# Routing stage of a fused transformer kernel: three buffers in place of two for the rows that are dispatched

### Which function is being tuned?

```python
def _L1_attn_ref(x, w_qkv, w_out):              # 16 heads of 8
    qkv = (x @ w_qkv.T).reshape(B, T, 3, H, hd)
    ...
    q = _apply_rope(q, cos, sin); k = _apply_rope(k, cos, sin)
    q_feat = jax.nn.elu(q * scale) + 1.0
    k_feat = jax.nn.elu(k) + 1.0
    kv = jnp.einsum('bhtd,bhtv->bhdv', k_feat, v)
    denom = jnp.maximum(jnp.einsum('bhtd,bhd->bht', q_feat, k_sum), 1e-06)
    out = jnp.einsum('bhtd,bhdv->bhtv', q_feat, kv) / denom[..., None]
    return out @ w_out.T

def _L1_ffn_ref(x, Wr, br, W1, b1, W2, b2):     # E = 16 experts, TOP_K = 2
    probs = jax.nn.softmax(xt @ Wr + br, axis=-1)
    w, idx = jax.lax.top_k(probs, TOP_K)
    w = w / jnp.clip(jnp.sum(w, axis=-1, keepdims=True), 1e-09)
    comb = comb.at[jnp.arange(T)[:, None], idx].add(w)
    h = jax.nn.gelu(jnp.einsum('td,edh->teh', xt, W1) + b1, approximate=False)
    o = jnp.einsum('teh,eho->teo', h, W2) + b2
    return xt + jnp.einsum('teo,te->to', o, comb)

x = x + _L0_attn_ref(_layernorm(x), ...)        # softmax attention
x = x + _L0_ffn_ref(_layernorm(x), ...)         # recurrence with gates
x = x + _L1_attn_ref(_layernorm(x), ...)
x = x + _L1_ffn_ref(_layernorm(x), ...)
```

### Which lines change?

A constant STORED = 3 is added, and `pay`, `pos` and `sent` have STORED members where they had PAIR = 2. Batch b uses member b % 3. ACT, DVE and POOL wait, before they write a member, for the transfers of batch b-3; the raise of the row numbers becomes STORED * TOP * TT, and one more iota fills the third buffer before the loop. The order of the instructions on each engine is as it was.

```diff
+STORED = 3
-        pay = [tmp(f"pay_{r}", [P, TOP, TT, ROW]) for r in range(PAIR)]
+        pay = [tmp(f"pay_{r}", [P, TOP, TT, ROW]) for r in range(STORED)]
-        pos = [tmp(f"pos_{r}", [P, TT, TOP], U32) for r in range(PAIR)]
+        pos = [tmp(f"pos_{r}", [P, TT, TOP], U32) for r in range(STORED)]
-        sent = [sig(f"sent{q}", 16 * TT * TOP) for q in range(PAIR)]
+        sent = [sig(f"sent{q}", 16 * TT * TOP) for q in range(STORED)]
...
-            for r in range(PAIR):
+            for r in range(STORED):
                 pool.iota(pay[r][:, :, :, D + 1].bitcast(I32), ...
...
-            def scatter(q, i, k):
+            def scatter(b, i, k):
+                q = b % STORED
                 pool.indirect_dma_start(out=disp, ... ap=pos[q][:, i, k:k + 1] ..., in_=pay[q][:, k, i, :] ...).then_inc(sent[q].sem, 16)
...
-                    if ids_up.due(b - PAIR, 1):
-                        pool.wait_ge(ids_up.sem, ids_up.at(b - PAIR))
+                    if ids_up.due(b - STORED, 1):
+                        pool.wait_ge(ids_up.sem, ids_up.at(b - STORED))
...
-                if active(n, 4 + PAIR) and active(n, 4):
+                if active(n, 4 + STORED) and active(n, 4):
                     b = n - 4
-                    pool.wait_ge(sent[b % PAIR].sem, sent[b % PAIR].at(b // PAIR - 1))
+                    q = b % STORED
+                    pool.wait_ge(sent[q].sem, sent[q].at(b // STORED - 1))
                     steady(pool, t)
-                    pool.tensor_scalar(pay[r][...], pay[r][...], float(PAIR * TOP * TT), None, ALU.add)\
+                    pool.tensor_scalar(pay[q][...], pay[q][...], float(STORED * TOP * TT), None, ALU.add)\
...
# DVE, weights of the rows
-                    if b >= PAIR:
-                        dve.wait_ge(sent[b % PAIR].sem, sent[b % PAIR].at(b // PAIR - 1))
-                    dve.tensor_tensor(pay[o][:, :, :, D], odds[:, :, :],
+                    if b >= STORED:
+                        dve.wait_ge(sent[b % STORED].sem, sent[b % STORED].at(b // STORED - 1))
+                    dve.tensor_tensor(pay[b % STORED][:, :, :, D], odds[:, :, :],
...
# ACT, the rows
-                    if b >= PAIR:
-                        act.wait_ge(sent[b % PAIR].sem, sent[b % PAIR].at(b // PAIR - 1))
-                    if res.due(b - PAIR):
-                        act.wait_ge(res.sem, res.at(b - PAIR))
+                    if b >= STORED:
+                        act.wait_ge(sent[b % STORED].sem, sent[b % STORED].at(b // STORED - 1))
+                    if res.due(b - STORED):
+                        act.wait_ge(res.sem, res.at(b - STORED))
                     for i in range(TT):
-                        act.activation(pay[o][:, :, i, 0:D], ...
+                        act.activation(pay[b % STORED][:, :, i, 0:D], ...
...
# PE
-                    turn(p_tb, pay[r][:, 0, :, :]).then_inc(x4T_p.sem, 1)
+                    turn(p_tb, pay[b % STORED][:, 0, :, :]).then_inc(x4T_p.sem, 1)
...
# SP, before the experts' reads
-        for q in range(PAIR):
-            sp.wait_ge(t["sent"][q].sem, t["sent"][q].at(B // PAIR - 1))
+        for q in range(STORED):
+            sp.wait_ge(t["sent"][q].sem, t["sent"][q].at((B - 1 - q) // STORED))
```

More of the change, by code:

```diff
@@ L1138, in iteration @@
                     pool.wait_ge(pos_s.sem, pos_s.at(b))
-                    if ids_up.due(b - PAIR, 1):
-                        pool.wait_ge(ids_up.sem, ids_up.at(b - PAIR))
+                    if ids_up.due(b - STORED, 1):
+                        pool.wait_ge(ids_up.sem, ids_up.at(b - STORED))
                     steady(pool, t)
-                    scatter(o, 0, 0)
+                    scatter(n - 5, 0, 0)
                 root_power(n, r)
                 if active(n, 5):
-                    scatter(o, 0, 1)
+                    scatter(n - 5, 0, 1)
                 if active(n, 5):
-                    scatter(o, 1, 0)
-                if active(n, 4 + PAIR) and active(n, 4):
+                    scatter(n - 5, 1, 0)
+                if active(n, 4 + STORED) and active(n, 4):
                     b = n - 4
-                    pool.wait_ge(sent[b % PAIR].sem, sent[b % PAIR].at(b // PAIR - 1))
+                    q = b % STORED
+                    pool.wait_ge(sent[q].sem, sent[q].at(b // STORED - 1))
                     steady(pool, t)
-                    pool.tensor_scalar(pay[r][:, :, :, D + 1].bitcast(I32), pay[r][:, :, :, D + 1].bitcast(I32), float(PAIR * TOP * TT), None, ALU.add)\
+                    pool.tensor_scalar(pay[q][:, :, :, D + 1].bitcast(I32), pay[q][:, :, :, D + 1].bitcast(I32), float(STORED * TOP * TT), None, ALU.add)\
                         .then_inc(ids_up.sem, 1)
                 if active(n, 5):
-                    scatter(o, 1, 1)
+                    scatter(n - 5, 1, 1)
             pipeline(pool, iteration, 5)
@@ L1320, in iteration @@
                     with nc.allow_low_precision(reason="one term of each sum is not zero, and it is a whole number"):
-                        dve.tensor_reduce(pos[o][:, :, :], mine[:, :, :, :], AX.X, ALU.add).then_inc(pos_s.sem, 1)
+                        dve.tensor_reduce(pos[b % STORED][:, :, :], mine[:, :, :, :], AX.X, ALU.add).then_inc(pos_s.sem, 1)
                 if active(n, 5):
                     b = n - 5
-                    dve.tensor_tensor(X[:, bass.ds(2 * b, 2), :], X[:, bass.ds(2 * b, 2), :], pay[o][:, 0, :, 0:D], ALU.add).then_inc(res.sem, 1)
+                    dve.tensor_tensor(X[:, bass.ds(2 * b, 2), :], X[:, bass.ds(2 * b, 2), :], pay[b % STORED][:, 0, :, 0:D], ALU.add).then_inc(res.sem, 1)
                 if active(n, 3):
@@ L1362, in iteration @@
                     if at(b, 0):
-                        act.wait_ge(s2.sem, 4)
+                        act.wait_ge(s2.sem, PAIR + STORED)
                     act.activation(KVones[o][:, :, 0:D], p_qkv[:, :].rearrange("p (i c) -> p i c", i=TT)[:, :, 2 * D:3 * D], ACT.Copy)\
@@ L1409, in iteration @@
                     act.wait_ge(nw.sem, nw.at(b + 3))
-                    if b >= PAIR:
-                        act.wait_ge(sent[b % PAIR].sem, sent[b % PAIR].at(b // PAIR - 1))
-                    if res.due(b - PAIR):
-                        act.wait_ge(res.sem, res.at(b - PAIR))
+                    if b >= STORED:
+                        act.wait_ge(sent[b % STORED].sem, sent[b % STORED].at(b // STORED - 1))
+                    if res.due(b - STORED):
+                        act.wait_ge(res.sem, res.at(b - STORED))
                     for i in range(TT):
-                        act.activation(pay[o][:, :, i, 0:D], X[:, bass.ds(2 * b + i, 1), :].broadcast_to([P, TOP, D]), ACT.Identity,
+                        act.activation(pay[b % STORED][:, :, i, 0:D], X[:, bass.ds(2 * b + i, 1), :].broadcast_to([P, TOP, D]), ACT.Identity,
                                        bias=root[r][:, 2, TT + i:TT + i + 1], scale=root[r][:, 0, TT + i:TT + i + 1]).then_inc(nm4.sem, 1)
```

### What does the profiler show before the change?

One profiled execution on the slowest core, in us unless ns is written; L12 is line 12 of the kernel. 1 busy time (PEld: TensorE's weight loads), 2 busy tenths in 40 slices (PEclk: granted clock), 3 DMA queues, 4 the chain that ended last, 5 costly groups with the idle time before them and its releaser, 6 DMA issues.

```text
span 621.9 us, 14283 instructions
## 1 busy us (share of the span) xinstructions
PE 500.3 (80%) x4164; PEld 336.5 (54%) x4164; DVE 408.5 (66%) x1038; ACT 345.3 (56%) x733; POOL 369.7 (59%) x637
## 2 busy tenths in 40 slices
PE   4767899999999999988868887787644899889900
PEld 4523455555555555444645565555433799888800
DVE  6767868788788888852347988887746255444206
ACT  2026757777777777667236676665521366555500
POOL 3545767777777777332331577776674177777750
PEclk8769989999999999999899989996855999999955
DMA  3767532433443343200071001110113333333229
GB/s 101 169 164 192 123 102 88 117 95 95 104 104 104 104 98 99 73 4 3 2 227 50 19 32 36 34 33 31 36 35 99 79 84 96 95 93 95 71 70 342
DMA packets 66459, 55.95 MB, mean 90 GB/s; under 512 B 8523, under 2 KB 59872, under 8 KB 66400
## 3 DMA queue, kind: packets, MB, share of 16 engines
q1 hardware_dynamic: 58584, 45.13, 27.4%
q0 software_dynamic: 4608, 8.47, 4.0%
q10 hardware_dynamic: 3208, 1.65, 1.1%
HBM read 30.54 MB, written 25.71 MB: 90 GB/s over the span
## 4 chain that ended last, share of the span: by engine, by line
PE 12%; issue 12%; POOL 9%; DMA 6%; DVE 6%; ACT 3%; SPq 1%; POOLq 1%; DVEq 0%; ACTq 0%
POOL disp L1114 4%; POOL back L1628 3%; PE p_qkv L1758 2%; DMA disp<-pay,pos 2%; DMA back<-XN2T,rows 2%; PE p_tb L1737 2%; DMA own<-back 1%; ACT rl L1406 1%; DMA rows<-disp 1%; PE p_tb L1444 1%; POOL root L1132 1%; DVE mv L1346 1%; PE p_u L1773 1%; PE p_h L1773 1%; PE p_u L1467 1%
## 5 line engine op out<-in xcount | busy, mean ns | idle before, releaser
L456 DVE TENSOR_REDUCE negmax<-p_dve 128x4 f32<-128x1024 f32 x128 | 156.2, 1223 | 47.5 <-PE p_dve L682 46.1
L574 ACT ACTIVATE probs<-p_exp 128x1024 f32<-128x1024 f32 x128 | 130.7, 1021 | 29.9 <-PE p_exp L656 29.4
L1628 POOL DMA_INDIRECT back<-XN2T,rows x80 | 82.4, 1029 | 41.7 <-issue 22.9
L1114 POOL DMA_INDIRECT disp<-pay,pos x64 | 68.8, 1074 | 37.0 <-DVE pos L1321 22.8
L673 PE MATMUL p_out<-probs,V 128*32 128x256 f32 x1024 | 75.6, 390 | 0.0
L656 PE MATMUL p_exp<-QS,KS 64*128 64x256 bf16 x512 | 50.8, 277 | 10.9 <-ACT probs L574 5.8
L682 PE MATMUL p_dve<-KS,QS 61*128 61x256 bf16 x512 | 51.5, 281 | 9.8 <-DVE negmax L456 9.7
L1718 ACT ACTIVATE hid<-p_qkv,own 128x128 f32<-128x128 f32 x160 | 45.7, 368 | 22.5 <-PE p_qkv L1758 21.9
L1758 PE MATMUL p_qkv<-XN2T,own 128*128 128x128 f32 x320 | 43.0, 277 | 2.5 <-ACT XN2T L1708 2.5
L1682 DVE COPY own<-expert 128x578 f32 x80 | 34.9, 478 | 11.7 <-issue 11.5
L1758 PEld LDWEIGHTS p_qkv<-XN2T,own 128*128 128x128 f32 x320 | 38.8, 191 | 3.7 <-ACT XN2T L1708 3.4
(11 more groups left out here) (267 smaller groups left out, 1205.6 us busy)
## 6 DMA issues: line engine op xcount, KB each, us to landing
scratch<-part SPq DMA_DIRECT2D x32, 192.0 KB, 2.1
KS<-scratch SPq DMA_DIRECT2D x32, 192.0 KB, 3.2
QS<-scratch SPq DMA_DIRECT2D x32, 192.0 KB, 4.4
rows<-disp SPq DMA_DIRECT2D x80, 65.0 KB, 1.9
scratch<-part SPq DMA_DIRECT2D x32, 128.0 KB, 1.9
own<-back SPq DMA_DIRECT2D x8, 512.0 KB, 6.7
expert<-in_W_dram SPq DMA_DIRECT2D x1, 2064.0 KB, 8.9
scratch<-part SPq DMA_DIRECT2D x32, 64.0 KB, 1.8
```

The source lines that it names most:

```text
L456: dve.tensor_reduce(negmax[q][:, i, :, 2 * hp:2 * hp + 2], p_dve[buf][:, :].rearrange("p (v w k) -> p v w k", v=HALF, k=S), AX.X, ALU.max, ...
L574: act.activation(probs[s % 4][:, :, :, :].rearrange("p v w q -> p (v w q)"), p_exp[:, :], ACT.Exp)\
L1114: pool.indirect_dma_start(out=disp, out_offset=bass.IndirectOffsetOnAxis(ap=pos[q][:, i, k:k + 1], axis=0), in_=pay[q][:, k, i, :], in_off ...
L1628: pool.indirect_dma_start(out=back, out_offset=bass.IndirectOffsetOnAxis(ap=rows[r][:, h, D + 1:ROW].bitcast(U32), axis=0), in_=y[r][:, h, :],
```

### How long did it take before?

| What | Value |
| --- | --- |
| Median time (3 runs) | 624.8 us |
| Profiled execution, time / span | 624.82 us / 621.9 us |
| Mean granted TensorE clock | 0.91 |
| Busy: PE, DVE, ACT, POOL | 80%, 66%, 56%, 59% |
| Scatters of the routing stage (L1114) | 64, 1074 ns each, first at 349.0, last at 476.1 us |
| Busy between 373.3 and 389.5 us (16.20 us) | PE 12.99, DVE 14.14, ACT 10.73, POOL 12.10 us |
| Granted clock 373.3 to 421 us / 421 to 441.5 / 441.5 to 471.4 | 1.00 / 0.68 / 0.61 |

### What was expected?

The prediction took ACT's exposed wait for scatters as the cost and nearly full POOL as the next limit, about 7.5 us per iteration. Gains of 7 and 2.3 us, about 9 us together, gave 615.8 us, between 611 and 620.5.

### What happened to the run time?

Change in run time: -2.5%.

With three buffers the kernel took 608.2 us (median of 4, 606.3 to 610.0) beside 624.5 us of the kernel before (median of 4, 620.9 to 625.9); the ratio is 0.975, 95% interval 0.970 to 0.980. The changed kernel was timed again against other runs of the kernel before: 610.35 against 622.6 us, ratio 0.980 (0.975 to 0.985). So the change is worth 12 to 16 us. The forecast was 615.8 us, and its lower bound 611.

A forecast was written before the change was run, and what follows sets the result against it.

The forecast's parts named there:

- The main cause of the gain: Routing stage: ACT's wait for the scatters of b-2, 12.8 us over eight places, should vanish with three buffers.
- 7 us from pairs of short and long iterations: Routing loop: a short plus a long iteration falls from 16.64 to about 15.2 us, 1.4 us for some five pairs.
- the floor of 7.5 us: Routing loop: POOL is nearly full, with only a 0.30 us issue gap, so no iteration gets under about 7.5 us.
- Nothing from the late batches: Late routing stage: no separate gain was named; only some five pairs of iterations and the last batch were counted.
- 2.3 us at the end: Last batch: ACT waits 3.92 us, but POOL idles only 2.79 before scatters that gate the experts' reads; 2.3 us gained.
- The sum: Whole routing stage: 7 us from the pairs and 2.3 us at the end, about 9 us gained; clock effects not counted.
- The feared other side: Routing stage: denser iterations bring the low clock earlier, TensorE lengthens ten iterations by over 1 us each: about 627; slower 0.03.
- POOL's own wait: Routing stage, before the ids are raised: this wait for scatters should likewise vanish with three buffers; no separate size given.

### Why the prediction fell short: the cause was right, its price too low

The main cause of the gain is what was named. With two buffers ACT must not write a batch's rows until the scatters of the batch two before have landed, and with three it waits for older ones. With three buffers in place and that one wait put back on ACT, the kernel took 623.9 us, as before (ratio 1.001, 0.998 to 1.005), and ACT stood idle 14.1 us for landings; without the wait it stood idle 0 us and the kernel took 608 to 610 us. The direction was right. The time, 608.2 us, fell under the forecast range of 611 to 620.5.

In what follows the table is the small table of tiles that DVE computes at the stage's end, and "the first profile" and "the second" are two profiled executions of the kernel before.

- *The landing is long, and the buffers have to cover it.* A scatter took 2.3 to 4.4 us from issue to landing, 2.4 in the median, while the instruction itself takes 1.02 us. The Trainium skill (DMA: Bandwidth & Descriptors, section "Anatomy of one DMA") puts a fixed cost of some 2.0 us on this path, most of it the confirmation that the write has landed; the trace's 2.4 us agree, but no run here splits them.
- *7 us from pairs of short and long iterations.* Right in size: over the first ten intervals between batches the gain was 7.5 us against the first profile and 5.5 against the second. The reason given for the floor of 7.5 us, that POOL is nearly full, is not the whole of it. It was read from a gap of 0.30 us said to begin the short iteration; that gap stands at its end (the scatter at 389.18 us), and it began at 381.58 us behind 1.87 us of idle time. With eight buffers, where POOL has 0.75 us to spare in an iteration without a raise, the period stayed at 7.45 us: POOL waits for DVE's places and DVE for POOL's inverse root.
- *Nothing from the late batches.* This step failed. The forecast counted five pairs and the last batch, and so left the four intervals between batches 10 and 14 at nothing, without a reason. They gained 2.8 us (32.73 to 29.93 us) against the first profile and 2.5 against the second. ACT's waits there were 0.63 and 0.95 us in the first, 3.0 us in all in the second. So the waits alone do not give the 2.8 us; from 424 to 436 us the granted clock was also 0.57 (first) and 0.72 (second) with two buffers and 1.00 with three, and how much of the gain that carries is not shown.
- *2.3 us at the end, because the last scatters gate the experts.* This step failed in its mechanism. Of ACT's last wait of 3.92 us only 2.3 were counted. But the experts' first turn, TensorE's transpose of the first rows read back, stood behind TensorE's start-up products (9.44 us), which wait for DVE's table and not for the scatters; the reads had arrived in time. The last interval between scatters fell by 2.5 us, and the table moved 1.9 us more than the scatters: 4.4 us. With the wait put back in the last batch alone, 4.44 us long, the same two terms came back as 2.6 and 1.9 us, and the kernel took 614.25 us.
- *The sum.* The three terms, 7.5 + 2.8 + 4.4, make 14.7 us up to the table where 9 were forecast; against the second profile it is 12.5. ACT had stood idle 13.7 and 14.2 us in these two, and the forecast turned only 9 us of this into gain. With all waits but the last put back, 10.0 us of waits made the scatters end 8.2 us later.
- *Chance.* The first profile also differs from that of the changed kernel by 2.6 us ahead of the stage, in code that the change does not touch. That code ended anywhere between 310.5 and 315.2 us in both kinds of kernel, later where the granted clock of 250 to 314 us was 0.95 to 0.97 and not 1.00. A second timing gave 610.35 against 622.6 us, a gain of 12.3 us; taken from 624.8 us that is 612.5, inside the forecast range, where the 16.3 us of the first timing are not. So how far the time fell below the range is in part luck; the two terms above were too low against either profile.
- *The feared other side.* The forecast's way to a loss was that denser iterations bring the low clock earlier. A dip did come earlier, 0.72 from 418 to 424 us where the kernel before had 1.00, but it was short: the clock was 1.00 again until 436 us, and the iterations there took 7.4 to 7.8 us, less than the 8.0 to 9.0 us of the same batches before. The third buffer for the places and for POOL's own wait brought nothing: with the places in two buffers the kernel took 610.9 us, with POOL's wait put back the table was ready at the same time within 0.2 us.

How much of the loss with two buffers passes through the clock stays open. Products added on TensorE raised it (0.91 from 440 to 460 us in the changed kernel, 0.50 without them) but took time themselves: 612.45 us.

### What carries over to other kernels?

When a buffer is refilled in lockstep with other engines, count its age from the last issue to the landing, not to the end of the instruction. An exposed wait on an engine that others follow in order came back here for four fifths or more, so discount it only for a second limit that the rows show in the same stretch. At a stage's end read what the next stage's first instruction really waits for, before a gain is cut down: here it was a small table, not the data. And take two profiles of the kernel before; two microseconds ahead of the change differed between executions of the same code.

### What was not expected?

- The raise of four numbers per partition on POOL took 0.23 us in most iterations with two buffers and 0.53 us in most with three, at the same size; it costs nothing here, since eight buffers with five raises fewer gave the same table within 0.1 us.
- The steady part with three buffers repeats to 0.1 us from profile to profile (first to last scatter 114.24 and 114.28 us), while with two it varies by 2.3 (127.09 and 124.75 us).
- With 18 start-up products fewer, 2.8 us of TensorE's work, the first turn came only 0.4 us sooner after the table. The change had brought two paths of the stage's end to the same length: with three buffers the reads of the rows wait 2.4 us for the last scatters to land, with two they waited 0 and 0.2 us.
